# Reordering fillers, small weight steps and the last store in a fused normalisation, attention and expert kernel

**Profiler page.** One profiled execution on the slowest core, in us unless ns is written; L12 is line 12 of the kernel. 1 busy time (PEld: TensorE's weight loads), 2 busy tenths in 40 slices (PEclk: granted clock), 3 DMA queues, 4 the chain that ended last, 5 costly groups with the idle time before them and its releaser, 6 DMA issues.

```text
span 52.8 us, 1219 instructions
## 1 busy us (share of the span) xinstructions
PE 45.1 (85%) x414; PEld 30.9 (58%) x414; DVE 35.0 (66%) x126; ACT 23.1 (44%) x59; POOL 24.2 (46%) x56
## 2 busy tenths in 40 slices
PE   1999698959899999995499999999968999999700
PEld 0326263744676644992498988366314689998400
DVE  3993336299996738889049985962869778759700
ACT  0371247020529599624059982042951862304200
POOL 4960400894388308999987235036000299100000
PEclk9999999999999999999999999999999999999999
DMA  0410210003799994000000000000000000000022
GB/s 0 123 26 0 37 13 1 14 11 58 241 202 210 183 252 102 0 0 0 0 0 0 0 12 6 0 0 6 0 0 0 0 0 0 12 0 0 0 50 50
DMA packets 3966, 2.13 MB, mean 40 GB/s; under 512 B 1639, under 2 KB 3959, under 8 KB 3960
## 3 DMA queue, kind: packets, MB, share of 16 engines
q1 hardware_dynamic: 3672, 1.99, 18.8%
q10 hardware_dynamic: 288, 0.07, 0.6%
HBM read 1.92 MB, written 0.13 MB: 39 GB/s over the span
## 4 chain that ended last, share of the span: by engine, by line
PE 43%; SPq 19%; DMA 11%; POOL 11%; DVE 5%; issue 3%; DVEq 0%; POOLq 0%
DMA b2n<-in_L_ffn_b_dram 11%; POOL w L405 6%; PE pair L443 6%; PE pair L724 4%; PE pair L740 4%; PE pair L701 4%; PE pair L614 3%; PE pair L654 3%; SPq L266 3%; SPq L263 3%; SPq L269 2%; PE pair L713 2%; SPq L259 2%; PE pair L828 2%; PE pair L647 2%
## 5 line engine op out<-in xcount | busy, mean ns | idle before, releaser
L443 PE MATMUL pair<-ones_bf 128*128 128x512 bf16 x28 | 9.5, 444 | 1.1 <-DVE ones_bf L1011 1.1
L412 POOL TENSOR_SCALAR comb<-slotrow,slotid 80x512 f16<-80x512 f16 x2 | 3.3, 1646 | 5.3 <-ACT slotrow L941 5.3
L1059 DVE TENSOR_REDUCE nz<-pair 128x4 f32<-128x1024 f32 x4 | 4.7, 1222 | 1.0 <-PE pair L489 1.0
L443 PEld LDWEIGHTS pair<-ones_bf 128*128 128x128 bf16 x28 | 2.8, 115 | 3.9 <-issue 1.9
L880 ACT ACTIVATE e<-pair 128x1024 f32<-128x1024 f32 x4 | 3.9, 1021 | 1.6 <-PE pair L515 1.6
L405 POOL TENSOR_TENSOR w<-w,w 128x512 f16<-128x512 f32 x4 | 4.5, 1146 | 0.1
L489 PE MATMUL pair<-qk 32*128 32x256 f32 x32 | 2.3, 398 | 0.8 <-ACT vone L871 0.6
L515 PE MATMUL pair<-qs,qk 32*128 32x256 f32 x32 | 2.8, 400 | 0.3 <-ACT qs L876 0.2
L1244 DVE TENSOR_SCALAR comb<-slotrow,slotid 80x512 f16<-80x512 f16 x6 | 2.3, 415 | 0.3 <-ACT slotrow L941 0.3
L701 PE MATMUL pair<-disp,x2t 128*128 128x320 f16 x8 | 1.9, 296 | 0.8 <-DVE disp L1237 0.8
L724 PE MATMUL pair<-w,hid 128*80 128x64 f32 x32 | 2.5, 236 | 0.0
(11 more groups left out here) (211 smaller groups left out, 114.9 us busy)
## 6 DMA issues: line engine op xcount, KB each, us to landing
w<-in_L_ffn_w_dram SPq DMA_DIRECT2D x3, 512.0 KB, 6.8
xa<-in_x_dram SPq DMA_DIRECT2D x1, 128.0 KB, 2.2
out_dram<-osb SPq DMA_DIRECT2D x2, 64.0 KB, 2.0
wqk_n<-in_L_conv_qw_dram ACTq DMA_DIRECT2D x1, 32.0 KB, 2.4
wqk_n<-in_L_conv_kw_dram ACTq DMA_DIRECT2D x1, 32.0 KB, 2.2
wvp_n<-in_L_conv_vw_dram SPq DMA_DIRECT2D x1, 32.0 KB, 2.2
wp_n<-in_L_conv_pw_dram SPq DMA_DIRECT2D x2, 16.0 KB, 2.1
vbb<-in_L_conv_vb_dram SPq DMA_DIRECT2D x1, 32.0 KB, 3.4
```

What stands on the lines that cost most here:

```text
L412: g.tensor_scalar(comb[:, e, :], slotrow[:, :], slotid[:, e:e + 1], None, ALU.is_equal).then_inc(s["comb_ok2"], 1)
L443: mm(bank[k][:, :], ones_bf[:, :], ones_bf[:, :].unsqueeze(1).to_broadcast([P, 4, P]), start=True, stop=True, skip_group_check=True)
L1059: v.tensor_reduce(out, pair[SB[b] // 2 + hp][:, :, :].rearrange("p h (c n) -> p h c n", c=CPB), AX, ALU.max, negate=True).then_inc(s["s_ma ...
```

**Starting point.**

- time, median of 2: 54.73 us (54.7 to 54.76)
- the profiled execution: 54.55 us, span 52.8 us
- granted TensorE clock, mean: 0.998
- busy, share of the span: PE 45.1 us (85%), DVE 35.0 (66%), POOL 24.2 (46%), ACT 23.1 (44%)
- fillers on PE (L443): 28 recorded, 9.5 us, mean 444 ns
- DMA: 2.13 MB, mean 40 GB/s, most of it between 10 and 21 us
- chain that ended last: PE 43%, SPq 19%, DMA 11%, POOL 11%, DVE 5%, issue 3%

**Task.**

```python
def _L0_conv_ref(x, ...):                      # stage 0, x is (2, 64, 16, 16)
    x_norm = group_norm(x, gn_w, gn_b)         # 8 groups
    q, k, v = (conv1x1(x_norm, w, b).reshape(B, 4, 16, 256) for w, b in ...)
    attn = softmax(einsum('bhdn,bhdm->bhnm', q, k) * 0.25)
    return conv1x1(einsum('bhnm,bhdm->bhdn', attn, v), pw, pb) + x

def _L1_attn_ref(x, ...):                      # stage 1, on layernorm(t), tokens x channels
    energy = (x @ Wq.T) @ (x @ Wk.T).T
    attn = softmax(energy, axis=-1)
    attn = attn / (1e-06 + sum(attn, axis=1))  # column sums
    t = (x - attn.T @ x) @ Wt.T + bt
    return x + relu(batch_norm(t))

def _L1_ffn_ref(h, ...):                       # stage 2, on layernorm(t), 512 tokens, 8 experts
    logits = x @ gate_w + gate_b
    idx = argmax(softmax(logits)); prb = its probability
    pos = place of the token in its expert (cumulative count), kept below 80
    hmid = relu(buf @ w1 + b1); ybuf = hmid @ w2 + b2
    return ybuf[idx, pos] * prb * kept         # then nan_to_num

x = _L0_conv_ref(x); t = tokens(x)
t = t + _L1_attn_ref(_ln_t(t)); t = t + _L1_ffn_ref(_ln_t(t))
```

**Change tried.** TensorE's program: the number of fillers at each place changes, those between the offsets of the two images and behind `numbering` go, half a filler is added at the start; the transpose of the group norm's vectors goes ahead of its fillers; the centred gate weights are a matmul of their own with a copy of their own (`gate_weights`), behind the offsets; the gate's matmuls go ahead of the first bias matmuls. The column sums' epsilon is spread over 128 rows. ScalarE copies `xs1` of both images ahead of the products and issues the second store. VectorE makes `cmat` and `idd` behind the group norm. SyncE issues the load of the value biases ahead of twelve small loads. The order scores, values, scores is the same in both kernels.

```diff
         prefer = sb("prefer", [P, NCH, NE])
-        epsrow = sb("epsrow", [1, CPB, C + 1])
+        epsrow = sb("epsrow", [P, CPB, C + 1])
         eblk = sb("eblk", [LO + NE, SLOTS], F16)
...
         lw = sb("lw", [P, NE + P])
-        lw2 = sb("lw2", [P, 2 * C + NE])
+        lw2 = sb("lw2", [P, 2 * C])
+        gwc = sb("gwc", [C, NE])
         qkp = sb("qkp", [P, P])
...
             c_eblk c_cmat bias_hi bias_ok xr_hi xr_ok
-            wqk_T wvp_T w1a_T vec_T vecg_T vec2_T cols_ok colg_ok lw_ok wqk_ok wv_ok wc_ok qkp_ps qkp_ok w1_ok
+            wqk_T wvp_T w1a_T vec_T vecg_T vec2_T cols_ok colg_ok lw_ok gw_ps gw_ok wqk_ok wv_ok wc_ok qkp_ps qkp_ok w1_ok
             bn_step w1_sum w1_cen
...
         IDENT16_OK, TRI_OK, SLOTNO_OK, SLOTID_OK, IDBASE_OK, PREFER_OK = range(1, 7)
-        W = (7, 3, 2, 0, 1, 4, 1, 2, 3, 2)
-        WF = (1, 1, 1)
+        W = (6, 5, 1, 0, 0, 2, 2, 2, 2, 4)
         block = ctx.enter_context(nc.Block())
...
         cols2, pwt = lw[:, 0:6], lw[:, NE:]
-        wtT, scb, gwc = lw2[:, 0:C], lw2[:, C:2 * C], lw2[0:C, 2 * C:]
+        wtT, scb = lw2[:, 0:C], lw2[:, C:2 * C]
         GB = 4
...
             sp.dma_start(wvp_n[0:C, :].rearrange("o (r c) -> o r c", r=2), twice(vw, [C, 2, C])).then_inc(s["d_wvp"], 16)
+            sp.dma_start(vbb[:, :], row(vb).to_broadcast([P, C])).then_inc(s["d_vb"], 16)
             sp.wait_ge(s["c_ones"], 10)
...
                 sp.dma_start(w1n[0:n, k, 0:C], w).then_inc(s["d_w1a"], 16)
-            sp.dma_start(vbb[:, :], row(vb).to_broadcast([P, C])).then_inc(s["d_vb"], 16)
             for r in range(2):
...
-            for b in range(B):
-                sp.wait_ge(s["osb_ok"], (1, 3)[b])
-                sp.dma_start(out[b].rearrange("c h w -> c (h w)"), osb[:, b, :]).then_inc(s["d_out"], 16)
+            sp.wait_ge(s["osb_ok"], 1)
+            sp.dma_start(out[0].rearrange("c h w -> c (h w)"), osb[:, 0, :]).then_inc(s["d_out"], 16)
             sp.wait_ge(s["d_out"], 16 * B)
...
             keep_warm(W[0], 3)
+            mm(bank[3][:, 0:2 * P], ones_bf[:, :], ones_bf[:, :].unsqueeze(1).to_broadcast([P, 2, P]), start=True, stop=True,
+               skip_group_check=True)
...
-            keep_warm(W[1], 3)
             pe.wait_ge(s["d_vecg"], 32)
             nc.tensor.transpose(bank[6][:, 0:2], vecg[:, :], ident[0:2, 0:2]).then_inc(s["vecg_T"], 1)
+            keep_warm(W[1], 3)
             pe.wait_ge(s["d_wvp"], 16)
...
                 pe.wait_ge(s["e_ok"], 2 * HP)
-                pe.wait_ge(s["c_cmat"], 1)
                 pe.wait_ge(s["w1_cen"], 1)
...
                 pe.wait_ge(s["w1_cen"], 2)
-                mm(X[:, C:2 * C], ones[0:C, :], bnd[:, :], start=True, stop=True)
-                mm(X[:, 2 * C:2 * C + NE], cmat[:, :, :].rearrange("c r k -> c (r k)"), gw32[:, :], start=True, stop=True).then_inc(s["w1a_T"], 1)
+                mm(X[:, C:2 * C], ones[0:C, :], bnd[:, :], start=True, stop=True).then_inc(s["w1a_T"], 1)
+
+            def gate_weights():
+
+                pe.wait_ge(s["c_cmat"], 1)
+                pe.wait_ge(s["d_vec2"], 112)
+                pe.wait_ge(s["en_exp"], NCH)
+                mm(bank[AB[1]][0:C, 0:NE], cmat[:, 0, :], gw32[:, :], start=True, stop=True).then_inc(s["gw_ps"], 1)
...
                 pe.wait_ge(s["g_ok"], b + 1)
-                mm(bank[XB[b]][:, 0:CPB * (C + 1)], ones[0:1, :], epsrow[0:1, :, :].rearrange("o a c -> o (a c)"), start=True,
+                mm(bank[XB[b]][:, 0:CPB * (C + 1)], ones[:, :], epsrow[:, :, :].rearrange("p a c -> p (a c)"), start=True,
                    stop=False, skip_group_check=True)
...
                 pe.wait_ge(s["t1_ok"], 1)
+                if b == 1:
+                    pe.wait_ge(s["gw_ok"], 1)
                 for c in range(CPB):
...
                     ch = b * CPB + c
-                    last = mm(bank[GB][:, ch * NE:(ch + 1) * NE], t1T[:, ch * P:(ch + 1) * P], gwc, start=True, stop=True)
+                    last = mm(bank[GB][:, ch * NE:(ch + 1) * NE], t1T[:, ch * P:(ch + 1) * P], gwc[:, :], start=True, stop=True)
                 last.then_inc(s["lg_ps"], 1)
...
                 project(b, 1)
-            keep_warm(W[4], 3)
+            keep_warm(1, 3)
             scores(0)
...
             column_eps(1)
-            pe.wait_ge(s["en_exp"], 1)
-            keep_warm(WF[0], 6)
             offsets(0)
-            keep_warm(WF[1], 6)
             offsets(1)
+            gate_weights()
             keep_warm(W[5], 6)
...
             numbering()
-            keep_warm(WF[2], 6)
             t1_T(0)
             t1_T(1)
-            pe.wait_ge(s["t1_ok"], 1)
             keep_warm(W[6], 3)
+            gate(0)
+            gate(1)
             expert_bias(0, 0)
             expert_bias(0, 1)
-            gate(0)
-            gate(1)
             keep_warm(W[7], 7)
...
                 act.wait_ge(s["w1a_T"], 1)
-                a.activation(lw2[:, :], bank[EB[0][0]][:, 0:2 * C + NE], ACT.Copy).then_inc(s["w1_ok"], 1)
+                a.activation(lw2[:, :], bank[EB[0][0]][:, 0:2 * C], ACT.Copy).then_inc(s["w1_ok"], 1)
...
                                  scale=lrs[:, 0, ch:ch + 1]).then_inc(s["ul_ok"], 1)
+
+            def gate_weights():
+                act.wait_ge(s["gw_ps"], 1)
+                a.activation(gwc[:, :], bank[AB[1]][0:C, 0:NE], ACT.Copy).then_inc(s["gw_ok"], 1)
...
             t0T_out(0)
+            t0T_out(1)
             product_out(0)
-            t0T_out(1)
             product_out(1)
...
             lifted(1)
+            gate_weights()
             t1_out(0)
...
             a.activation(osb[:, 1, 0:P], bank[OB[1][0]][0:C, 0:P], ACT.Copy).then_inc(s["osb_ok"], 1)
+            act.wait_ge(s["osb_ok"], 3)
+            act.dma_start(out[1].rearrange("c h w -> c (h w)"), osb[:, 1, :]).then_inc(s["d_out"], 16)
...
             v.memset(epsrow[:, :, 0:C], 0.0).then_inc(s["c_ones"], 1)
-            v.memset(epsrow[:, :, C:C + 1], ATT_EPS).then_inc(s["c_ones"], 1)
+            v.memset(epsrow[:, :, C:C + 1], ATT_EPS / P).then_inc(s["c_ones"], 1)
             v.memset(vecs2[:, :], 0.0).then_inc(s["c_ones"], 1)
...
             v.memset(wc[:, :, C:P], 0.0).then_inc(s["c_ones"], 1)
-            dve.wait_ge(s["c_ident"], 1)
-            v.tensor_scalar(cmat[:, :, :], ident[0:C, 0:C].unsqueeze(1).to_broadcast([C, 2, C]), 1.0 / C, None, ALU.subtract).then_inc(s["c_cmat"], 1)
...
+            dve.wait_ge(s["c_ident"], 1)
+            v.tensor_scalar(cmat[:, :, :], ident[0:C, 0:C].unsqueeze(1).to_broadcast([C, 2, C]), 1.0 / C, None, ALU.subtract).then_inc(s["c_cmat"], 1)
+            ident_pairs()
             keys(0)
...
             residual_low()
-            ident_pairs()
             sums_T(0)
```

**Forecast.** The prediction took the bias load to bound the kernel up to about 25 us, then fillers in the chain. Its terms, 0.5 + 0.25 + 0.2 + 0.1 = 1.05 us, took 54.73 to 53.7 us, range 53.3 to 54.4.

**Outcome.** The edit saved 2.1% of the run time.

In its three undisturbed executions of 11 the changed kernel took 53.4 to 53.7 us, 0.979 of the time of the kernel before (95% interval 0.975 to 0.983; its median is 54.77 us), some 1.15 us less. Four further executions stood at 54.2 to 55.3 us and four at 64.9 to 65.2, so that the median of all is 55.25 us, above that of the kernel before, and the trace that was taken is of one of the slowest kind.

A forecast was written before the change was run, and what follows sets the result against it.

The forecast's parts named there:

- The fillers around the offsets: Two fillers around the offsets' matmuls, 0.32 and 0.21 us in the chain, both go: t1 and its inverse root 0.5 us earlier.
- The logits behind the inverse root: Between t1 and the logits: PE is early, so the logits follow the root's end instead of the gate's matmuls, 0.25 us.
- The counts no longer behind a filler: Between the choice of experts (38.13 us) and the counts (38.41), which stood behind a filler: up to 0.2 us more gained.
- The second store: At the end: issued by ScalarE instead of behind the first on SyncE, it starts about 0.1 us earlier.
- The early part gives nothing: Before the bias landing at 19.74 us: reordered early work gains nothing; the value biases' earlier load may advance it 0.1 us.
- The way to the other side: Fewer fillers between 30 and 36 us: clock falls for some 2 us of matmuls, 55.7 us; slower by over 2%: 0.06.

**Why the prediction came out right in the sum and wrong in several of its terms.**

The forecast was 1.05 us less, 53.7 us; measured are some 1.15 us less, 53.56 us, in its best executions (the median of all is 55.25). The main cause is the stretch between the first layer norm of stage 1 and the logits: TensorE reaches the offsets, the transposes of t1 and the gate earlier. From the start of GpSimd's first inverse root to t1 it took 8.50 us before and 8.04 in the changed kernel with seven start fillers, and from t1 to the logits 2.99 and 2.76: 0.69 us together, over half of the gain. With 0.25 us behind the last copy, 0.03 us at the counts and 0.03 us at the start of the stretch this is the 1.0 us between the two spans, 52.8 and 51.8 us. That the forecast sum, 1.05 us, is so close to it is in part luck: it had 0.22 us too much for the fillers and 0.17 too much for the counts, and it lacked 0.18 us of a change that it gave nothing and 0.15 at the store. The traced execution of before, 54.55 us, was 0.2 to 0.3 us under the median of its kernel; this makes up the rest of the 1.15 us. That the order of the loads is behind it, by the landing of the expert biases, is likely and not shown.

**The fillers around the offsets: mechanism right, size too large.** The prediction counted 0.5 us for two fillers around the matmuls of the offsets that stood in the chain with 0.32 and 0.21 us. Taken out of the kernel before alone, they gave 0.41 us (0.25 to 0.58) in time, and in the trace 0.28 us from the start of the inverse root to t1 (8.50 to 8.22). The fillers had hidden weight loads: with them the 16 matmuls of the offsets took 1.68 us in the chain, without them 1.93, since their loads alone take 1.86 us. So 0.25 of the 0.53 us came back.

**The epsilon matmul: missed.** The matmuls that add the epsilon to the column sums stand just ahead of the offsets, and the change spreads the epsilon over 128 rows. The prediction had no term for it and gave no reason. It is worth 0.18 us by the traces: with the epsilon on one row the changed kernel took 8.22 us over that stretch, with 128 rows 8.04. These two sizes, 0.28 and 0.18, make up the 0.46 us that were forecast as 0.5 for the fillers alone. The trace shows why: with 128 rows the weight loads of the epsilon and of the offsets start 0.22 and 0.28 us before the matmuls ahead of them end, with one row only 0.07 us before. The epsilon's group takes 0.50 us with 128 rows and 0.64 with one, and the offsets, which are bound by their loads, take 1.73 and 1.93. Together TensorE ends the offsets 0.34 us earlier. Only 0.18 us of it reach t1: with 128 rows the wait that ends last ahead of t1 is no longer the offsets (ended at 32.20 us) but the lifted terms, products that GpSimd makes for the same tile (ended at 32.49), so a still faster TensorE would gain nothing there. In time, the one-row variant is 0.14 us slower by the medians of two different chips, which its interval does not separate from zero; what is shown is the trace. The Trainium skill, page TensorE: Matmul & The Clock Gate, section Part 2, says that TensorE can pull a weight load ahead of running matmuls if the row groups do not conflict or the background weight buffer is its target; the traces agree that loads go ahead, by 0.22 and 0.28 us over 128 rows. No run here says why the one-row group holds them to 0.07 us.

**The logits behind the inverse root: right.** The prediction had the gate's matmuls early, so that the logits follow GpSimd's second inverse root: forecast 0.25 us, measured 0.23 by the traces (from t1 to the logits 2.99 and 2.76 us). The gate's matmuls now end before the root does, 35.63 against 35.78 us, and the root is the wait that ends last. No run changed the gate's place alone.

**The counts no longer behind a filler: wrong.** The prediction had the counts of tokens per expert start right behind the choice of experts: forecast up to 0.2 us, measured 0.03. But three fillers (0.75 us) stood right ahead of the counts and two of them (0.54 us) still do. The fillers for the most part changed places: t1's transposes, two fillers, the gate, bias matmuls, two fillers, bias matmuls and two more fillers fill TensorE from t1 on, and in the trace with seven start fillers the two ahead of the counts end at 37.83 us by the chain, while the choice of experts had been ready at 37.40. The step that failed is the count of TensorE's own program. Between t1 and the counts the fillers in the chain went from seven (1.83 us) to six (1.51), 0.32 us less, but the transposes took 0.63 us there and the gate 0.98, before 0.44 and 0.79, 0.38 us more. It is what the offsets showed: before, the weight loads of the transposes and of the gate started 0.38 and 0.29 us ahead of their place in the chain, behind a filler or the matmuls in front, now 0 and 0.07 us.

**The second store: right, size too small.** Issued by ScalarE it was forecast to start 0.1 us earlier. Alone it gave 0.25 us (0.05 to 0.44), an interval that holds the forecast too; in the traces the stretch behind the last copy went from 2.67 us to 2.47 with this alone, and to 2.42 in the changed kernel. The issue of the second store ended 0.81 us behind the last copy before and 0.59 us with this alone, since it no longer waits for the issue of the first store.

**The early part gives nothing: mechanism right, size open.** The step was that all early work ends ahead of the landing of the expert biases, so only the landing counts, 0.1 us. It did stay the wait that counts, in every trace taken at the upper rate: GpSimd starts within 0.06 us of it. But the landing itself moves. With the whole early part as before the changed kernel took 54.00 us in place of 53.56, and the landing was at 20.14 us in place of 19.70. With only the load of the value biases put back, right in front of the large weights, the landing was at 20.08 us in the one trace, 0.38 us later, but three of the executions took 53.58 to 53.73 us, 0 to 0.2 us more. How much of the 0.44 us this load explains stays open: these runs were on different chips, and the landing differs between traces of one load order too (19.74 to 20.14 us in five with this load late, 19.55 and 19.70 in two with it early). The Trainium skill, page DMA: Bandwidth & Descriptors, section Queues, rings and completion order, says that each of the DMA engines takes the descriptors of a ring in order. That agrees with a 2 KB load that took 5.7 to 6.4 us behind the large weights, where the input's 128 KB, with nothing ahead of it, took 2.2 us.

**The way to the other side: it is real, in part of the executions, and it was put too small.** The prediction had the clock falling behind the stretch with fewer fillers, for 55.7 us, and held 6 in 100 for slower. In the changed kernel with seven start fillers and the value biases' load put back, the granted clock fell to 0.58 and 0.56 between 38 and 42 us in an execution of 54.45 us. Two further executions of that kernel and two with the epsilon on one row took 55.7 to 56.2 us, near the 55.7 of the prediction, with a mean granted clock of 0.927 to 0.937 against 0.961 in the traced one: the clock fell there for longer, though without a trace it is not known where. One of the changed kernel's 11 executions, 54.21 us, has 0.967. That is 6 of 31 executions with the later stages changed (five of the six on one chip), while none of the 30 executions of the kernel before that were measured beside the variants has a mean below 0.989. The larger loss was not thought of at all: at the start. With six and a half start fillers 4 of 11 executions took about 65 us, and in the one that was traced TensorE stayed at its lower level until about 37 us. With seven start fillers none of 20 executions took that long. The two were measured in different sessions, so that the half filler decides it is likely and not shown. Of the changed kernel's executions at 55.1 to 55.3 us there is no trace, and their cause is open.

**What to carry to other kernels.**

A filler in the chain is worth less than its duration where the weight loads of the next matmuls run behind it, and fillers that are only moved go on standing in the chain: lay out the engine's whole program against the arrival of each input before counting a gain. Where a small load is the wait that ends last, everything before it can be fast without a gain. When an engine in the chain gets faster, look for the wait that now ends last, here the lifted terms on GpSimd. Trim fillers at the start last and judge them by many executions, since half a filler less there gave nothing that can be seen (53.56 us with and without it) and went with 11 us more in a third of the executions.

**What the runs showed of the hardware beyond that.**

- The clock's column is not the whole story. In the execution of 64.89 us the recorded granted clock is 1.0 throughout, but the fillers ran at 0.45 us each for 512 columns, which is the 1.2 GHz level, and the score matmuls at 0.67 us against 0.40. The chain of that execution, with six start fillers and then five:

```profile
1.11 2.74 PE pair L442 x6
...
5.09 2.25 PE pair L442 x5
...
43.75 0.54 PE pair L442 x2
```

The same five fillers, in the timeline of the kernel with seven at the start:

```profile
5.06 1.25 PE L442 MATMUL pair<-ones_bf 128*128 128x512 bf16 x5
```

In both, TensorE had been busy nearly without a gap since 1.11 us; in one the upper level came by about 5 us, in the other near 37 us, and TensorE was busy for 11.00 of the 11 us from 26 to 37. The Trainium skill, page TensorE: Matmul & The Clock Gate, section Part 1, says that the array starts at the lower level and that the point of the rise differs between runs of one kernel, by half a microsecond to either side. The traces agree on the first, as the start fillers took 0.45 us each in both, but the rise differed by some 32 us between these two kernels and cost 11 us of time; here the measurement decides.

- A matmul group that contracts over one row cost more than one over 128 rows with the same columns: 0.64 against 0.50 us in the chain.
- The granted clock fell to 0.58 and 0.56 of full in two slices of 2 us although TensorE is recorded as busy for 2.00 of 2.00 us in them and in the two slices before.
- A store of 64 KB issued by ScalarE took 0.55 us to issue and 2.0 us to land, the same as on SyncE (0.54 and 2.0).
